# Routed rows that carry their sum, probability and node number; experts that finish and scatter them; slots counted in six groups

### What does this kernel compute?

```python
# xn = layernorm(x); a = the graph layer's result; b = the mixer's result
x = x + a + b
h = layernorm(x)
logits = h @ gate_w + gate_b                 # 8 experts
probs = softmax(logits); idx = argmax(probs); prb = probs[idx]
pos = (number of earlier nodes with the same idx)
kept = pos < C                               # C = ceil(1.25 * 6250 / 8) = 977
buf[idx, pos] = h                            # kept nodes only
hmid = relu(buf @ w1[e] + b1[e])             # 256 -> 1024
ybuf = hmid @ w2[e] + b2[e]                  # 1024 -> 256
y = ybuf[idx, min(pos, C - 1)] * (prb * kept)
y = nan_to_num(y, nan=0, posinf=1e4, neginf=-1e4)
out = x + y
```

### Which lines change?

- Each row sent to `xbuf` is 260 values wide: the sum before normalising (256), the probability, the node number, the mean and the reciprocal deviation. It is sent straight from the accumulator in SBUF. Slots that nobody takes hold the node number 1e6, and an index out of bounds is skipped.
- The sum `x` is also stored to the output while pairs stream.
- Slots are counted in six groups of pairs. Five picks and four counts stand between the pairs, with at most two scatters a pair; the rest comes after the last pair.
- `experts` normalises the rows it loads, and VectorE, ScalarE and GpSimd scale, clean, add and scatter the result to the output in each turn. Loads of rows have four buffers instead of two. `combine` is gone.
- The loops of both phases are written out instead of being looped on the engines.

The core of the diff:

```diff
@@ -47,7 +47,9 @@
 CAP = -(-5 * N // (4 * EXPERTS))
 SLOTS = 1000
 ZEROED = EXPERTS * SLOTS // NT
-XROWS = EXPERTS * SLOTS + N
+PROB, TOKEN, MEAN, RSTD = D, D + 1, D + 2, D + 3
+XCOLS = D + 4
+NOBODY = 1e6
...
-                         self.m.zeros[0:16, 0:D].rearrange("p (a d) -> p a d", a=1).to_broadcast([16, ZEROED // 16, D])
+                         self.m.zeros[0:16, :].rearrange("p (a d) -> p a d", a=1).to_broadcast([16, ZEROED // 16, XCOLS])
...
-def route(nc, m):
-
+def route(nc, m, out):
...
+    PAIRS = NT // 2
+    ENDS = (4, 9, 14, 18, 22, PAIRS)
+    STARTS = (0,) + ENDS[:-1]
+    SPAN = 2 * max(b - a for a, b in zip(STARTS, ENDS))
+    PICKED = {5: 0, 10: 1, 15: 2, 19: 3, 23: 4}
+    PLACED = {7: 0, 12: 1, 17: 2, 21: 3}
+    PER_PAIR, LOT = 2, 5
...
+                def x2_out(p):
+                    spread_rows(sp, of_pair(out, p), m.acc[:, 2 * p:2 * p + 2, 0:D], out_sent)
+                for p in range(PAIRS):
+                    if p >= 4:
+                        sp.wait_ge(added, p - 3)
+                    spread_rows(sp, tin[:, p % 4], of_pair(m.mix_d, p), inn[p % 4])
+                    if p >= 4:
+                        x2_out(p - 4)
+                for p in range(PAIRS - 4, PAIRS):
+                    sp.wait_ge(added, p + 1)
+                    x2_out(p)
+                sp.wait_ge(out_sent, LANDED * PAIRS)
...
+                def scatter(t):
+                    g = next(g for g in range(len(ENDS)) if t < 2 * ENDS[g])
+                    lot = t // LOT
+                    if lot >= 2 and t % LOT == 0:
+                        pool.wait_ge(scattered[lot % 2], 16 * LOT * (lot // 2))
+                        pool.sem_inc(m.hold, 1)
+                    pool.wait_ge(slots_ready, g + 1)
+                    pool.sem_inc(m.hold, 1)
+                    pool.indirect_dma_start(
+                        out=m.xbuf[:, :], out_offset=bass.IndirectOffsetOnAxis(ap=slot_i[:, t:t + 1].bitcast(U32), axis=0),
+                        in_=m.acc[:, t, 0:XCOLS], in_offset=None, bounds_check=EXPERTS * SLOTS - 1, oob_is_err=False
+                    ).then_inc(scattered[lot % 2], 16)
+
+                constants()
+                placed = away = 0
+                for p in range(PAIRS):
                     pool.wait_ge(var_ready, p + 1)
-                    pool.tensor_tensor(rstd[:, u, :], var[:, u, :], m.half[0:NODES_T, :].to_broadcast([NODES_T, 2]), ALU.pow
-                                       ).then_inc(rstd_ready, 1)
-                over_pairs(nc.gpsimd, turn)
-                pool.iota(eid[:, :], pattern=[[1, EXPERTS]], base=0, channel_multiplier=0,
-                          allow_small_or_imprecise_dtypes=True).then_inc(made, 1)
-                pool.memset(tri[:, :], 1.0).then_inc(made, 1)
-                pool.memset(zero[:, :], 0.0).then_inc(made, 1)
-                pool.iota(spare[:, :], pattern=[[NODES_T, NT]], base=EXPERTS * SLOTS, channel_multiplier=1,
-                          allow_small_or_imprecise_dtypes=True).then_inc(made, 1)
-                pool.wait_ge(made, 4)
-
-                pool.affine_select(out=tri[:, :], in_=tri[:, :], compare_op=ALU.is_ge, fill=0.0, base=0,
-                                   pattern=[[1, NODES_T]], channel_multiplier=-1).then_inc(made, 1)
+                    pool.tensor_tensor(m.acc[:, 2 * p:2 * p + 2, RSTD], var[:, p % 2, :],
+                                       m.half[0:NODES_T, :].to_broadcast([NODES_T, 2]), ALU.pow).then_inc(rstd_ready, 1)
+                    if p - 1 in PLACED:
+                        placed = 2 * ENDS[PLACED[p - 1]]
+                    upto = min(away + PER_PAIR, placed)
+                    for t in range(away, upto):
+                        scatter(t)
+                    away = upto
+                for t in range(away, NT):
+                    scatter(t)
+                for u in range(2):
+                    pool.wait_ge(scattered[u], 16 * sum(t // LOT % 2 == u for t in range(NT)))
...
+                def picks(g):
+                    a, b = tiles(g)
+                    n = b - a
+                    wide = [NODES_T, n, EXPERTS]
+                    rep = lambda v: v.rearrange("p (t a) -> p t a", a=1).to_broadcast(wide)
+                    lab = lab8[:, :].rearrange("p (a e) -> p a e", a=1).to_broadcast(wide)
+                    here = logit[:, a:b, :]
+                    if g == 0:
...
+                    me.done(dve.tensor_reduce(top[:, a:b], here, AX, ALU.max))
+                    me.wait()
+                    me.done(dve.tensor_tensor(here, here, rep(top[:, a:b]), ALU.subtract))
+                    me.wait()
+
+                    me.done(dve.scalar_tensor_tensor(pick[:, 0:n, :], here, 0.0, lab, ALU.is_ge, ALU.mult))
+                    me.wait()
+                    me.done(dve.tensor_reduce(first[:, a:b], pick[:, 0:n, :], AX, ALU.min))
+                    me.wait()
+                    dve.tensor_tensor(hot[:, g % 2, 0:EXPERTS * n].rearrange("p (e t) -> p t e", e=EXPERTS), lab, rep(first[:, a:b]),
+                                      ALU.is_equal).then_inc(hot_ready, 1)
...
+                    me.done(dve.tensor_tensor_scan(running[:, 0:EXPERTS * (n + 1)], within[:, 0:EXPERTS * (n + 1)],
+                                                   totals[:, 0:EXPERTS * (n + 1)], 0.0, ALU.mult, ALU.add))
+                    me.wait()
+                    me.done(dve.tensor_tensor(by_e(before, n), by_e(running, n + 1)[:, :, 0:n], got(0), ALU.add))
+                    me.done(dve.memset(by_e(within, n + 1)[:, :, 0], 1.0))
+                    me.wait()
+                    me.done(dve.tensor_tensor(by_e(before, n), by_e(before, n), by_e(hot[:, g % 2, :], n), ALU.mult))
+                    me.wait()
+                    me.done(dve.tensor_reduce(pos[:, a:b], by_e(before, n).rearrange("p e t -> p t e"), AX, ALU.add))
+                    me.wait()
+                    me.done(dve.tensor_scalar(over[:, a:b], pos[:, a:b], float(CAP), NOBODY, ALU.is_ge, ALU.mult))
+                    me.done(dve.scalar_tensor_tensor(slot[:, a:b], first[:, a:b], float(SLOTS), pos[:, a:b], ALU.mult, ALU.add))
+                    me.wait()
+                    dve.scalar_tensor_tensor(slot_i[:, a:b], slot[:, a:b], float(EXPERTS * SLOTS), over[:, a:b], ALU.add, ALU.add
+                                             ).then_inc(slots_ready, 1)
+                add_up(0)
+                for p in range(PAIRS):
+                    if p + 1 < PAIRS:
+                        add_up(p + 1)
+                    normalise(p)
+                    if p in PICKED:
+                        picks(PICKED[p])
+                    if p in PLACED:
+                        places(PLACED[p])
+                for g in range(len(ENDS)):
+                    if g not in PICKED.values():
+                        picks(g)
+                    if g not in PLACED.values():
+                        places(g)
...
-                with nc.scalar.Fori(0, NT // 10) as i:
-                    act.wait_ge(ring_used, i + 1)
-                    for u in range(2):
-                        act.copy(ring[:, u], xn_all[:, bass.ds(i * 10 + u * 5, 5), :]).then_inc(ring_ready, 1)
-                with nc.gpsimd.Fori(0, NT // 10) as i:
-                    pool.tensor_copy(m.slot10[:, :], slot_i[:, bass.ds(i * 10, 10)]).then_inc(slot_moved, 1)
-                    pool.wait_ge(slot_moved, i + 1)
-                    for k in range(10):
-                        if k % 5 == 0:
-                            pool.wait_ge(ring_ready, i * 2 + (k // 5 + 1))
-                            pool.sem_inc(m.hold, 1)
-                        pool.indirect_dma_start(
-                            out=m.xbuf[:, :], out_offset=bass.IndirectOffsetOnAxis(ap=m.slot10[:, k:k + 1].bitcast(U32), axis=0),
-                            in_=ring[:, k // 5, k % 5, :], in_offset=None).then_inc(scattered, 16)
-                    pool.wait_ge(scattered, 160 * i + 160)
-                    pool.sem_inc(ring_used, 1)
...
+def experts(nc, m, out):
...
+        xr = sb(nc, scope, "xr", [NODES_T, 4, HT, XCOLS])
+        xn = sb(nc, scope, "xne", [NODES_T, 2, HT, D])
+        who = sb(nc, scope, "who", [NODES_T, 4, HT], I32)
...
+                    if n >= 4:
+                        sp.wait_ge(rows_ready, (n - 3) * HT)
+                        sp.wait_ge(named, n - 3)
+                    spread_rows(sp, xr[:, n % 4], m.xbuf[n * W:n * W + W, :].rearrange("(k p) d -> p k d", p=NODES_T), x_in[n % 4])
...
+                    for k in range(HT):
+                        act.wait_ge(y_ready, n * HT + k + 1)
+                        act.activation(y[:, n % 2, k, :], y[:, n % 2, k, :], ACT.Copy, scale=xr[:, n % 4, k, PROB:PROB + 1]
+                                       ).then_inc(y_scaled, 1)
...
+                def normalise(n, first):
+                    if n == TURNS:
+                        return
+                    rows_in(dve, n)
+                    if n >= 2:
```

(180 more changed lines are left out.)

319 lines of the change are left out of this document (99 added, 220 removed).

### What did one profiled run look like?

The page is one execution under the profiler, slowest core; times in us unless marked ns, Lnnn a source line. Parts: engine busy times, 40 slices in busy tenths (PEclk is TensorE's granted clock), DMA queues, the critical chain, the costliest instruction groups (busy, mean ns, idle before and its releaser), DMA issues. The chain is left out here.

```text
span 3406.0 us, 61927 instructions
## 1 busy us (share of the span) xinstructions
PE 2575.0 (76%) x14567; PEld 1893.4 (56%) x14567; DVE 2010.5 (59%) x5593; ACT 1435.0 (42%) x4060; POOL 1861.1 (55%) x2041
## 2 busy tenths in 40 slices
PE   5778888888888867578888888888886219999910
PEld 4645555555555546456666666666765206666610
DVE  5357777777777777467777777777777201111135
ACT  1256767676767645434343444443432101111111
POOL 3277777777777721377777777777751430000044
PEclk9968888888888889888888888888885559999965
DMA  6865655555655537645555555555532132222123
GB/s 166 211 178 167 174 165 166 165 167 163 172 165 169 165 81 214 205 139 153 151 145 148 148 147 147 152 147 148 150 97 74 39 105 63 89 62 88 36 70 87
DMA packets 296687, 466.30 MB, mean 137 GB/s; under 512 B 76463, under 2 KB 211222, under 8 KB 296452
## 3 DMA queue, kind: packets, MB, share of 16 engines
q0 software_dynamic: 93008, 239.72, 25.9%
q1 hardware_dynamic: 177872, 200.08, 20.1%
q10 hardware_dynamic: 25572, 23.83, 2.6%
HBM read 380.99 MB, written 82.33 MB: 136 GB/s over the span
## 5 line engine op out<-in xcount | busy, mean ns | idle before, releaser
L1137 POOL DMA_INDIRECT conv_rows<-tab,conv_idx x1664 | 1597.3, 960 | 493.9 <-issue 470.3
L1399 DVE TENSOR_TENSOR acc<-acc,ps_conv_pA 125x265 f32 (+1 forms) x1664 | 702.1, 422 | 464.5 <-PE ps_conv_pA L1503 334.2
L1503 PE MATMUL ps_conv_pA<-conv_wr,conv_hot 128*125 128x265 f32 x1664 | 598.3, 482 | 8.0 <-DVE acc L1399 3.3
L1503 PE MATMUL ps_conv_pA<-conv_rows,conv_hot 128*125 128x257 f32 x1664 | 555.3, 440 | 34.2 <-issue 29.9
L1503 PEld LDWEIGHTS ps_conv_pA<-conv_wr,conv_hot 128*125 128x125 f32 x1664 | 347.0, 228 | 115.3 <-issue 48.0
L1503 PEld LDWEIGHTS ps_conv_pA<-conv_rows,conv_hot 128*125 128x125 f32 x1664 | 327.3, 212 | 93.1 <-issue 31.8
L1185 ACT ACTIVATE conv_hot<-iota,dl_all 128x125 f32<-128x125 f32 x832 | 261.9, 386 | 110.6 <-PE ps_conv_pA L1503 107.5
L2112 POOL MEMSET zeroc<- 125x1280 f32 x1 | 1.2, 1164 | 481.1 <-POOLq L2189 481.1
L1340 DVE TENSOR_TENSOR conv_wr<-conv_rows,ps_conv_pX 128x1056 f32<-128x1056 f32 x208 | 259.6, 1248 | 0.7 <-ACT ps_conv_pX L1194 0.7
L1336 DVE TENSOR_SCALAR conv_hot<-iota,dl_all,conv_ex 128x125 f32<-128x125 f32 x832 | 235.0, 358 | 0.7 <-ACT conv_ex L1194 0.7
L1170 ACT ACTIVATE conv_dl_b<-conv_dl_b,lane 128x2048 bf16<-128x2048 bf16 x104 | 207.7, 1997 | 61.4 <-PE ps_conv_pE L1463 36.8
(11 more groups left out here) (289 smaller groups left out, 3806.7 us busy)
## 6 DMA issues: line engine op xcount, KB each, us to landing
conv_dl_b<-step_dl SPq DMA_DIRECT2D x104, 512.0 KB
conv_rows<-tab,conv_idx POOLq DMA_INDIRECT x1664
w<-in_L_ffn_w_dram SPq DMA_DIRECT2D x16, 1024.0 KB
z_d<-skip_out SPq DMA_DIRECT2D x50, 224.0 KB
z<-z_d SPq DMA_DIRECT2D x25, 448.0 KB
xbuf<-zeros SPq DMA_DIRECT2D x50, 160.0 KB
xr<-xbuf SPq DMA_DIRECT2D x17, 448.0 KB
conv_flags<-step_flag SPq DMA_DIRECT2D x468, 8.1 KB
```

The lines of the kernel that those rows point to most:

```text
L1137: pool.indirect_dma_start(out=rows[:, u, k, :], out_offset=None, in_=table[:, :], in_offset=bass.IndirectOffsetOnAxis(ap=idx[:, u, k:k + 1 ...
L1399: dve.tensor_tensor(part, part, pA[(u * GROUP + k) % len(pA)][0:NODES_T, 0:W].rearrange("p (a c) -> p a c", a=1), ALU.add).then_inc(add_do ...
L1503: pe.matmul(pA[(u * GROUP + k) % len(pA)][0:NODES_T, 0:W], hot[:, k, :], rows[:, u % RING, k, 0:C] if folded else wr[:, q % 2, k % CHUNK, ...
```

### How long did it take before?

| | us |
|---|---|
| time, median of 3 runs (lowest to highest) | 3422.43 (3421.66 to 3423.89) |
| the profiled execution's own time, beside its span | 3407.69, 3406.0 |
| busy: TensorE, VectorE, GpSimd, ScalarE | 2575.0, 2010.5, 1861.1, 1435.0 |
| indirect scatters to `xbuf` (50), busy | 59.1 |
| indirect gathers from `ybuf` (50), busy | 70.6 |
| granted clock of TensorE over the span | 0.837 |

### Faster or slower?

Run time went down by 6.8%.

| | before | after |
|---|---|---|
| time, median of 4 runs (lowest to highest), us | 3422.05 (3409.99 to 3423.89) | 3188.44 (3171.59 to 3196.75) |
| span of the profiled execution, us | 3406.0 | 3190.0 |

The ratio is 0.9322, with a 95% interval from 0.9294 to 0.935: 233.6 us by the medians, 216.0 us between the two profiled executions.

The account below looks back on a forecast made before the run. VectorE's work was to hide under the experts, where TensorE keeps the pace, and scatters under the pair stream. 3422 - 85 + 21 - 141 + 7 = 3224, taken as 3220 us; 8 in 10 between 3190 and 3252.

Parts of the forecast that it names:

- the two large terms: Scatters moved beside the pair stream, 85 us gained, and finishing moved into the experts' turns, 141 us gained.
- The stretch behind the stream: After the last pair: 18 of 50 scatters remain, some 29 us plus about 4 us landing; 85 us gained.
- 21 us given back by the slot work in the stream: Pair stream: VectorE takes five picks and four placements, some 90 steps at 0.2 to 0.3 us, costing 21 us.
- The 152 us behind the experts: Gathering, finishing and storing after the experts go, except some 11 us for the last row tile; 141 us gained.
- Finishing a row tile: Experts' turns: six steps about 2.5 us, under 3 us with eviction, against TensorE's 3.5 us; TensorE keeps the pace.
- 2 us for normalising ahead of the first turn: Start of the experts: normalising the loaded rows before the first turn costs 2 us.
- 5 us for collisions of VectorE and GpSimd: Experts' turns: 5 us allowed for VectorE colliding with GpSimd's issues.
- The way to the slower side: Experts: finish, scatter, landing in line with TensorE, near 8 us for each of 64, 3730 us; slower given 0.03.
- the slot term: Pair stream: the 21 us given back for slot work that VectorE takes in.

### Why was the prediction right, and where a term was off?

The forecast was 3220 us, in a range from 3190 to 3252; the median came out at 3188.44, 1.6 us under the low end. (The measured ratio, 0.9322, of the 3422.43 us that the forecast started from would be 3190.4.) Direction, mechanism and the two large terms held, and one term of the sum was mis-sized.

**The main cause of the gain** is that the finishing stage, 155.3 us in which TensorE stood idle, went into the experts' turns, where TensorE bounds the time. Behind TensorE's last product 12.7 us are left: 142.7 us gained. With that stage put back alone the kernel took 3333.7 us instead of 3188.4, 145 us more, and with the cleaning steps left out of the turns the experts took 455.15 us against 455.22 with them: hidden work, not smaller work.

**The second cause** is the stretch from the last power to the last scatter, 117.8 us before and 29.9 after. With no scatter between the pairs it took 75.3 us, so the overlap is worth 45 us there, and 43 us in the kernel's time. The other 42.5 us came with the change in any case. Slots of all groups but the last were known early, so GpSimd no longer stood from 2656.8 to 2678.6 us, 21.8 us, before its first scatter (0.6 us in the run with no scatter between the pairs). And scatters straight from the accumulator, with no ring of copies to drain after every ten, stand 1.50 us apart instead of 1.92 (96 us for 50), 21 us in all.

Step by step:

- *The stretch behind the stream, 33 us instead of 118, landing counted: 85 us gained.* Right. From the last power to the last scatter's end it fell by 87.9 us. 20 scatters at 1.50 us stood there; the forecast had 18, since the loop puts two more behind the last power.
- *In exchange 21 us given back by the slot work in the stream.* **This step failed, by its size.** The stream grew by 4.7 us, from 84.2 to 88.9. Slot work itself cost 15.2 us, six under the estimate: with no scatters beside it the stream took 85.75 us, which is that and 24 bare pairs (pairs with no slot work beside them) at 2.94 us, 70.6 us. Scatters beside it added 3.1 us. What the sum left out is that the rewritten stream is faster in itself: a bare pair takes 2.94 us where it took 3.51, 13.7 us over 24 pairs. 0.33 us of each is the loops written out, and 0.24 us is VectorE's wait for its own normalised rows (with it put back, a bare pair took 3.18 us and the stream 5.0 us more). The 0.33 us is read from early pairs: with only its loops written out the old stream took 3.18 us a pair at first, but behind the twelfth pair some 3.44, one round of turning rows, copying them and multiplying them by the gate in the old order of TensorE's steps, and it gained 5.1 us in all. The change has another order, which takes this bound away. How much of the 13.7 us hangs on the order, in a stream where slot work leaves the other engines time between the pairs, no run shows. 15.2 and 3.1 less 13.7 is 4.6, within rounding the 4.7 measured.
- *The 152 us behind the experts go but for 11: 141 us.* Right: 142.7, with 12.7 left.
- *Finishing a row tile takes about 2.5 us beside the eviction, under the 3.5 us of TensorE: it fits, barely.* Right: 2.59 us, with 0.52 us of VectorE's time left. The predicated copy that it was worked out from, 0.32 us and start-up, took 0.45 us. Done with the cleaning twice, it no longer fitted: 49 us more in 16 turns.
- *2 us for normalising ahead of the first turn, 5 us for collisions of VectorE and GpSimd.* Too much: 0.8 us and 0.2 us. The experts take 455.2 us, before 455.0. Single steps do collide, as the last section shows, but in time that VectorE has to spare.
- *The way to the slower side, each row tile's finish, scatter and landing in a line with TensorE.* It did not come: TensorE was busy for 454.4 of the 455.2 us.

By stages the terms added up to 198 us gained, and the forecast took 202; 225 were measured, and 16 of the 27 us between 198 and 225 are the slot term alone. The median's gain of 233.6 us holds some 9 us more, which no stretch of the change shows; the profiled executions spread by more than that before routing begins (first power at 2571.8 us and at 2588.9 us with the same early code).

### What carries over to other kernels?

A stage in which the bounding engine stands idle is worth its whole length once its work fits into the other engines' idle time under the bound. Check that per unit between two hand-overs (here a row tile in 3.45 us), not by sums over the stage: with VectorE busy for two thirds of the stage, TensorE already waited. When a diff also rewrites the loop around the work it moves, price the loop again: the waits and loop instructions it drops can pay for most of the work that it takes in.

### What did the runs show that I had not expected?

**Loop instructions and a wait that no busy time shows.** A pair took 3.51 us in a loop (3.55 behind the first one) and, early in the stream, 3.18 us written out, with the same steps and waits, and 2.94 us without the wait. The Trainium skill ("Advanced Engine Details and Errata", section Control Flow Timing) puts a compare-and-branch at about 108 ns. The trace agrees with a cost of that kind in so far as every fourth pair of the loop, where it turned back, took 3.77 us beside 3.40 to 3.54 us for the others, 0.3 us more. That is some three times one such branch, and the others, too, stood above the 3.18 us of the written-out form; what the rest consists of stays open.

**VectorE waits where GpSimd prepares a scatter.** In the experts' stage the step that makes the second mask took 293 ns at least and 295 ns in the median, but up to 739 ns. The statistics of that tile (ns, min/median/max), and one stretch of the timeline of all engines:

```profile
L2146 DVE TENSOR_SCALAR maske<-ye x64: 293/295/739, 2747.7 to 3181.7; 125x256 uint32<-125x256 f32 x64
```

```profile
3146.17 1.36 POOL L2180 DMA_INDIRECT out_dram<-ye,who  x1 [11.37 <-DVE ye L2151]
3146.61 0.45 DVE L2144 COPY_PREDICATED ye<-maske,zeros 125x256 f32<-125x256 uint32 x1
3147.10 0.55 DVE L2146 TENSOR_SCALAR maske<-ye 125x256 uint32<-125x256 f32 x1
```

Here a scatter was being prepared as the step began, and the step took 0.55 us and ended just behind the scatter's preparation (3147.65 and 3147.53). Of the 64 steps, 32 began beside a scatter: 30 of them took 0.55 us or more and ended 0.10 to 0.13 us behind the scatter's preparation. Of the 32 others, 31 took 0.29 us. One step (at 2924.36) took 0.29 us although its scatter went on 0.38 us longer, so this holds with an exception. The Trainium skill ("SBUF — State Buffer", section Who interferes with whom) says that a VectorE step in a two-port mode and GpSimd take a shared pair of ports by turns, whoever comes first holding it. The trace agrees for this step, if it ran in such a mode, which no run shows by itself. The two predicated copies, with two inputs each, stayed at 445 to 477 ns throughout, also where one began beside a scatter, as at 3146.61 above.

**A backlog shows up a stage later.** With the cleaning doubled in the second product, TensorE waited 35.0 us in the first product of the following turns, and 4.4 us ahead of the second, for hidden values too and never for an output bank. The pause cost clock too, at times: behind four of the fifteen pauses of some 2.3 us the granted clock was 0.80 over half a first product, which took 8.67 us, and behind the others such a half took 6.97 us at 1.00.
